# Two-layer gated cross-attention and feed-forward kernel: the value product of each head with high and low parts side by side, projection groups moved between slots, the last batch's tail reordered

**Profiler page.** The page is one execution under the profiler, slowest core; times in us unless marked ns, Lnnn a source line. Parts: engine busy times, 40 slices in busy tenths (PEclk is TensorE's granted clock), DMA queues, the critical chain, the costliest instruction groups (busy, mean ns, idle before and its releaser), DMA issues. The chain is left out here.

```text
span 1100.8 us, 22305 instructions
## 1 busy us (share of the span) xinstructions
PE 1033.6 (94%) x7055; PEld 954.9 (87%) x7055; DVE 803.6 (73%) x2017; ACT 715.5 (65%) x1853; POOL 517.7 (47%) x628
## 2 busy tenths in 40 slices
PE   5899999999999999999999999999998768889995
PEld 4899899999999999999999999999997758879983
DVE  4657786868787777778786868787777765866665
ACT  4655767676766767676767676766766545646650
POOL 3413246455454645454546455554644224574450
PEclk9999999999999999999999999999999889989997
DMA  5432122222323232222222222222123522354379
GB/s 180 112 111 54 44 57 68 57 65 61 81 56 84 55 79 67 74 62 52 70 59 68 55 68 61 58 57 68 50 46 103 177 63 81 124 159 159 134 209 289
DMA packets 79840, 98.46 MB, mean 89 GB/s; under 512 B 14939, under 2 KB 71901, under 8 KB 79728
## 3 DMA queue, kind: packets, MB, share of 16 engines
q1 hardware_dynamic: 70400, 80.08, 27.2%
q0 software_dynamic: 8784, 16.96, 4.5%
q10 hardware_dynamic: 544, 0.00, 0.0%
HBM read 41.98 MB, written 23.03 MB: 59 GB/s over the span
## 5 line engine op out<-in xcount | busy, mean ns | idle before, releaser
L942 POOL TENSOR_TENSOR prob<-prob,rinv 112x750 f32<-112x750 f32 x128 | 184.3, 1440 | 244.0 <-DVE rinv L1614 243.7
L1032 ACT ACTIVATE prob<-ps_s,negmax 112x375 f32<-112x375 f32 x256 | 144.2, 571 | 59.6 <-DVE negmax L1608 56.8
L1621 DVE TENSOR_TENSOR pT_lo<-ps_pt,pT_hi 125x672 fp32r<-125x672 f32 x128 | 108.5, 848 | 62.5 <-ACT pT_hi L1169 62.5
L1712 PE MATMUL ps_kv<-ctxT_hi,wkv 128*128 128x376 f32 x512 | 138.4, 351 | 2.1 <-DVE v_lo L1281 1.2
L1608 DVE TENSOR_REDUCE negmax<-ps_s 112x2 f32<-112x750 f32 x128 | 119.0, 929 | 3.1 <-PE ps_s L1960 3.0
L1712 PE MATMUL ps_kv<-wkv,ctxT_hi 128*125 128x512 f32 x384 | 110.6, 410 | 1.1 <-DVE k_low L1277 0.2
L1022 ACT ACTIVATE v_hi<-ps_kv 125x512 fp32r<-125x512 f32 x96 | 57.4, 597 | 80.1 <-PE ps_kv L1712 80.0
L1970 PE MATMUL ps_pt<-ident,prob 112*125 112x112 f32 x768 | 103.8, 271 | 2.3 <-POOL prob L942 2.3
L901 POOL DMA_INDIRECT places<-ysb,place_i x72 | 71.8, 997 | 70.8 <-ACT ysb L1105 60.0
L1169 ACT ACTIVATE pT_hi<-ps_pt 125x672 fp32r<-125x672 f32 x128 | 93.6, 732 | 6.1 <-PE ps_pt L1970 0.4
L1970 PEld LDWEIGHTS ps_pt<-ident,prob 112*125 112x125 f32 x768 | 94.3, 189 | 2.6 <-POOL prob L942 2.5
(11 more groups left out here) (312 smaller groups left out, 2707.3 us busy)
## 6 DMA issues: line engine op xcount, KB each, us to landing
kx<-k_low SPq DMA_DIRECT2D x256, 94.0 KB, 2.2
xg<-rows_by_expert SPq DMA_DIRECT2D x72, 128.0 KB, 2.1
qx_hi<-qx_hi SPq DMA_DIRECT2D x64, 112.0 KB, 2.3
zb<-places SPq DMA_DIRECT2D x16, 448.0 KB, 14.7
ctx_in<-in_ctx SPq DMA_DIRECT2D x16, 375.0 KB
stage_w<-in_L_ffn_mlp_w SPq DMA_DIRECT2D x16, 256.0 KB, 5.0
arena<-in_L_ffn_mlp_w SPq DMA_DIRECT2D x16, 256.0 KB, 6.0
stage_w<-in_L_xattn_w_kv SPq DMA_DIRECT2D x4, 512.0 KB, 9.3
```

What stands on the lines that cost most here:

```text
L942: e_prob.done(eng.tensor_tensor(prob[0:TQ, p % 2, :, :], prob[0:TQ, p % 2, :, :], rinv[:, 2 * p:2 * p + 2].unsqueeze(2).broadcast_to([TQ, ...
L1032: e_exp.done(eng.activation(prob[0:TQ, p % 2, half, :], S[0:TQ, half, 0:SK], ACT.Exp, bias=negmax[:, h:h + 1], accum_out=rowsum[:, h:h + 1]))
L1621: e_pt_lo.done(eng.tensor_tensor(pT_lo[:, :, :, :].rearrange("p h k t -> p h (k t)"), PT[0:KEYT, :, 0:NKEY * TQ], pT_hi[:, :, :, :].bitcas ...
L1712: last = eng.matmul(out_, lhs(i, k), rhs(j, k), start=(n == 1), stop=(n == KT * len(PASSES)))
```

**Starting point.**

| | before |
|---|---|
| median of 3 runs | 1103.94 us (1101.07 to 1105.6) |
| profiled execution: time, span | 1102.55 us, 1100.8 us |
| TensorE matmul busy | 1033.6 us (94%) |
| VectorE busy | 803.6 us (73%) |
| ScalarE busy | 715.5 us (65%) |
| GpSimd busy | 517.7 us (47%) |
| mean granted clock of TensorE | 0.982 of full speed |

**Computes.**

```python
# layer 0, cross attention
xn = layernorm(x); q = xn @ w_q; k, v = split(context @ w_kv)   # 16 heads x 64, 375 keys
attn = softmax(einsum('bqhd,bkhd->bhqk', q * 64**-0.5, k))
out = einsum('bhqk,bkhd->bqhd', attn, v)                        # the value product
x = x + tanh(g) * tanh(gate) * (out @ w_out + b_out)
x = x + tanh(g) * fft_mix(layernorm(x))                         # layer 0, feed-forward
x = x + tanh(g) * single_head_attention(layernorm(x), context)  # layer 1, attention
x = x + tanh(g) * top4_of_16_experts(rmsnorm(x))                # layer 1, feed-forward
```

**Change tried.** The value product takes one matmul for each head and block of keys: its stationary operand holds the head's 64 high and 64 low columns of the values side by side, its moving operand the high and the low half of the transposed probabilities (2 x 112 columns), so that six matmuls of 224 columns per pair give all four products of the parts, low x low too, in four blocks for each head. ScalarE copies out the high x low block and, for both heads in one instruction, the low x high block; VectorE adds this to the high x high block (two instructions of 64 x 112), and GpSimd adds the two sums (128 x 112) into `oT`. Values are written in the new layout. The next pair's product waits for VectorE's addition. Besides, the slots of the projection groups (`KV_AT`), of the first norm, of routing, of the last batch's tail steps, of the turned expert weights (`ON_KV`) and of the expert tiles are set anew; two of the four loads of the first weight are issued later, by ScalarE's queue; `base_row` and `xm` become one buffer.

```diff
--- before.py
+++ after.py
-ON_KV = {0: 7, 1: 7, 2: 11, 3: 13, 4: 14, 5: 16, 6: 17, 8: 18, 11: 20, 12: 20, 13: 20, 14: 21}
+ON_KV = {0: (7, 7), 1: (8, 8), 2: (11, 11), 3: (13, 13), 4: (14, 14), 5: (16, 16), 6: (17, 17), 8: (18, 18), 11: (19, 20), 12: (20, 20), 13: (20, 20), 14: (21, 21)}
 ON_S = {7: 16, 9: 17, 10: 19, 15: 20}
 LOAD_AT = {4: 9, 5: 10, 6: 12, 7: 12}
 S_USE = {n: i for i, n in enumerate(ON_S)}
 S_AT = {at: n for n, at in ON_S.items()}
-TILE_SLOTS = [22, 22, 23, 24, 24, 25, 26, 27, 29, 30, 30, 31, 32, 32, 32, 34, 34, 35, 35, 37, 37, 37, 38, 41,
-              41, 41, 43, 44, 45, 45, 47, 47, 48, 50, 51, 51, 51, 51, 51, 51, 51, 52]
+TILE_SLOTS = [22, 22, 24, 25, 25, 26, 26, 27, 28, 30, 31, 31, 32, 32, 32, 34, 34, 35, 35, 37, 37, 37, 38, 40, 41, 41, 43, 44, 45, 45, 47, 47, 48, 50, 50, 51, 51, 52, 52, 52, 52, 52]
...
-        v_hi = t("v_hi", [128, NKEY, INNER], F32R)
-        v_lo = t("v_lo", [128, NKEY, INNER], F32R)
+        vx = t("vx", [128, NKEY, NH, 2, DH], F32R)
         prob = t("prob", [128, 2, 2, SK])
-        pT_hi = t("pT_hi", [KEYT, 2, NKEY, TQ], F32R)
-        pT_lo = t("pT_lo", [KEYT, 2, NKEY, TQ], F32R)
+        pTx = t("pTx", [KEYT, 2, 2, NKEY, TQ], F32R)
+        pT_hi, pT_lo = (pTx[:, n, :, :, :] for n in range(2))
...
-        base_row = t("base_row", [TQ, D])
...
+        base_row = xm = t("xm", [TQ, D])
...
+        o_sum = t("o_sum", [64, 2, TQ])
+        o_add = t("o_add", [128, TQ])
...
+        e_o_act, e_o_sum = event("e_o_act", NP), event("e_o_sum", NP)
...
+        v_heads = vx[:, :, :, :, :].rearrange("p k h j d -> p k j h d")
+        O_ALL = OT[:, 0:4 * TQ].rearrange("p (h j t) -> p h j t", h=2, j=2)
...
-        KV_AT = (("v", 1, 0), ("x", 0, -5), ("k", 2, 1), ("q", 0, -3), ("r", 0, 36), ("k", 7, 10),
-                 ("v", 3, 6), ("q", 1, 3), ("v", 4, 9), ("c", 0, -5), ("c", 1, -4), ("k", 5, 7),
-                 ("k", 0, -3), ("v", 2, 2), ("e", 0, 39), ("k", 4, 5), ("v", 5, 10), ("k", 6, 9),
-                 ("k", 3, 3), ("k", 1, -1), ("v", 0, -1))
-
-        KV_ONCE = [("w", 2 * n + half, B - 1, at) for n, at in ON_KV.items() for half in range(2)]
+        KV_AT = (('k', 6, 8), ('k', 1, -1), ('k', 5, 7), ('v', 1, 0), ('v', 4, 7), ('v', 0, -1), ('k', 2, 1), ('k', 4, 5), ('x', 0, -5), ('e', 0, 40), ('k', 7, 10), ('q', 1, 3), ('c', 1, -4), ('q', 0, -3), ('k', 3, 3), ('c', 0, -5), ('v', 2, 1), ('r', 0, 36), ('k', 0, -3), ('v', 3, 6), ('v', 5, 10))
+
+        KV_ONCE = [("w", 2 * n + half, B - 1, at) for n, ats in ON_KV.items() for half, at in enumerate(ats)]
         KV_ONCE += [("n", 0, PLANNED[0], 39), ("o", 0, PLANNED[0], 51), ("l", 0, PLANNED[0], 56),
                     ("n", 0, PLANNED[1], 39), ("o", 0, PLANNED[1], 46), ("p", 0, PLANNED[1], 48),
                     ("l", 0, PLANNED[1], 50)]
-        AT_LN, AT_XN, AT_XB0 = -10, -8, 3
-
-        T_EARLY = ((0, 20, 20), (1, 22, 21), (6, 29, 27), (8, 30, 28), (9, 32, 30), (10, 34, 30))
-        T_LATE = ((2, 22, 21), (3, 24, 23), (4, 25, 24), (5, 26, 25), (7, 29, 27))
+        AT_LN, AT_XN, AT_XB0 = -8, -6, 3
+        KV_AT_X = min(at for kind, _, at in KV_AT if kind == "x")
+        NORMED = ((20, True), (23, False))
+        COMPARE, RANK, ROUTE, STATS_OF = (35, False), (35, False), 35, 0
+
+        T_EARLY = ((0, 20), (1, 22), (3, 24), (6, 29), (8, 30))
+        T_LATE = ((2, 22), (4, 25), (5, 26), (7, 29), (9, 31), (10, 33))
+        LAST_EARLY = ((0, 20), (1, 21), (6, 27), (8, 28), (9, 30), (10, 30))
+        LAST_LATE = ((2, 21), (3, 23), (4, 24), (5, 25), (7, 27))
...
-            for n, half in ((0, 0), (2, 1), (1, None), (3, None)):
+            for n, half in ((0, 0), (2, 1)):
                 load(w_kv_part(w_kv_in, n), w_kv_part(wide(w_kv), n), ld_wkv[n])
-                if half is not None:
-                    load(wq[:, :, half * 512:(half + 1) * 512], wide(w_q)[:, :, half * 512:(half + 1) * 512], ld_wq[half])
+                load(wq[:, :, half * 512:(half + 1) * 512], wide(w_q)[:, :, half * 512:(half + 1) * 512], ld_wq[half])
...
-                        eng.wait_ge(kv_dve, KV_LO[KV_USE["e", 0, tb.off - 1] + 1])
+                        eng.wait_ge(f_base, 16 * tb.off)
+                    else:
+                        eng.wait_ge(s_b2, 1)
...
+                for p in range(NP):
+                    st = due(g, AT_O[p] + 1)
+                    if st:
+                        e_o_sum.wait_ge(eng, st, p + 1)
+                        e_oT.done(eng.tensor_tensor(oT[:, p, :], oT[:, p, :], o_add[:, :], ALU.add))
...
-                    ins = eng.activation(v_hi[0:KEYT, n % NKEY, n // NKEY * 512:(n // NKEY + 1) * 512],
-                                         bank[0:KEYT, :], ACT.Copy)
+                    heads = slice(n // NKEY * NP, (n // NKEY + 1) * NP)
+                    ins = eng.activation(v_heads[0:KEYT, n % NKEY, 0, heads, :],
+                                         bank[0:KEYT, :].rearrange("p (h d) -> p h d", d=DH), ACT.Copy)
...
+                if g == AT_SPLIT[0]:
+                    for n in (1, 3):
+                        eng.dma_start(w_kv_part(w_kv_in, n), w_kv_part(w_kv.rearrange("(k p) n -> p k n", p=128), n)
+                                      ).then_inc(ld_wkv[n], 16)
...
+                            e_o_sum.wait_ge(eng, st, p)
+                            eng.activation(o_sum[:, :, :], O_ALL[64:128, :, 0, :], ACT.Copy)
                             for half in range(2):
-                                rows_ = slice(64 * half, 64 * half + 64)
-                                last = eng.activation(oT[rows_, p, :], OT[rows_, half * TQ:(half + 1) * TQ],
+                                last = eng.activation(oT[64 * half:64 * half + 64, p, :], O_ALL[0:64, half, 1, :],
                                                       ACT.Copy)
-                            e_oT.done(last)
+                            e_o_act.done(last)
...
-                    at = slice(n // NKEY * 512, (n // NKEY + 1) * 512)
-                    ins = eng.tensor_tensor(v_lo[0:KEYT, n % NKEY, at], bank[0:KEYT, :],
-                                            v_hi[0:KEYT, n % NKEY, at].bitcast(F32), ALU.subtract)
+                    heads = slice(n // NKEY * NP, (n // NKEY + 1) * NP)
+                    ins = eng.tensor_tensor(v_heads[0:KEYT, n % NKEY, 1, heads, :],
+                                            bank[0:KEYT, :].rearrange("p (h d) -> p h d", d=DH),
+                                            v_heads[0:KEYT, n % NKEY, 0, heads, :].bitcast(F32), ALU.subtract)
...
+            def norms(g, end):
+
+                for n, (at, late) in enumerate(NORMED):
+                    tb = also(g, at, 20 + 2 * n)
+                    if tb and end == (late or tb is BATCH[B - 1]):
+                        e_rs_t.wait_ge(eng, tb, n + 1)
+                        normed(tb, n)
+
+            def compare(tb):
+
+                e_tl.wait_ge(eng, tb, 11)
+                e_tl_dve.done(eng.tensor_tensor(gl[:, :], TL[0:TQ, 0:NE], gbrow[0:TQ, :], ALU.add))
+                e_tl_dve.wait_ge(eng, tb, TL_READ[10][1])
+                e_gmax.done(eng.tensor_reduce(rs[:, 0:1], gl[:, :], AX.X, ALU.max, negate=True))
+                g_j = gl[:, :].unsqueeze(1).broadcast_to([TQ, NE, NE])
+                g_e = gl[:, :].unsqueeze(2).broadcast_to([TQ, NE, NE])
+                ct(eng.tensor_tensor(cmp_b[:, :, :], g_j, g_e, ALU.is_equal))
+                ct(eng.tensor_tensor(cmp_a[:, :, :], g_j, g_e, ALU.is_gt))
+
+            def rank(tb):
+
+                ct.wait_ge()
+                ct(eng.tensor_tensor(cmp_b[:, :, :], cmp_b[:, :, :], earlier[0:TQ, :, :], ALU.mult))
+                ct.wait_ge()
+                ct(eng.tensor_tensor(cmp_a[:, :, :], cmp_a[:, :, :], cmp_b[:, :, :], ALU.add))
+                ct.wait_ge()
+                ct(eng.tensor_reduce(rk[:, 0, :], cmp_a[:, :, :], AX.X, ALU.add))
+                ct.wait_ge()
+                e_seen.wait_ge(eng, tb, 0)
+                e_mask.done(eng.tensor_scalar(mask[:, :], rk[:, 0, :], TOPK - 0.5, None, ALU.is_lt))
+
+            def routing(g, end):
+
+                for (at, late), last, work in ((COMPARE, 34, compare), (RANK, 35, rank)):
+                    tb = also(g, at, last)
+                    if tb and end == (late and tb is not BATCH[B - 1]):
+                        work(tb)
+
+            def add_blocks(g):
+
+                for p in range(NP):
+                    st = due(g, AT_O[p] + 1)
+                    if st:
+                        e_o_act.wait_ge(eng, st, p + 1)
+                        e_oT.wait_ge(eng, st, p)
+                        for half in range(2):
+                            last = eng.tensor_tensor(o_add[64 * half:64 * half + 64, :], O_ALL[0:64, half, 0, :],
+                                                     o_sum[:, half, :], ALU.add)
+                        e_o_sum.done(last)
...
-                for n, at, last_at in T_EARLY:
-                    tb = also(g, at, last_at)
-                    if tb:
```

(61 more changed lines are left out.)

**Effect.** Change in run time: +1.1%.

The changed kernel takes 1115.56 us (median of 10 runs, 1113.92 to 1116.98) against 1103.89 us for the kernel before: a ratio of 1.011, 95% interval 1.0094 to 1.0126. The profiled executions have spans of 1100.8 us before and 1115.6 us after.

A forecast was written before the change was run, and what follows sets the result against it. The prediction took TensorE to bound the kernel in the middle batches: 1104 us, less 42 for matmuls, plus 6 for waits, less 3 for the moved order, made 1065 us, range 1049 to 1083.

The forecast's parts named there:

- TensorE bound the middle batches: In the middle batches, TensorE's matmuls are busy 523 of 528 us; work taken off there shortens the path directly.
- The saving per matmul: In each pair's value product, three of nine matmuls go at 0.11 us each: 384 matmuls, 42 us of TensorE time.
- The size of the added work: Behind the value product: VectorE additions 0.27 us each (69 us), ScalarE copy 0.35 us (45 us), GpSimd addition 0.25 us (32 us).
- What the added work costs: In the middle stretch, VectorE at about 87% and ScalarE at about 78% give TensorE waits of some 6 us.
- The rival: Next pair's product waits for VectorE, 0.4 us late at 128 pairs: 51 us, about 1113 us; chance of slower 0.03.
- The moved order: Moved groups, deferred loads and new tail order add no work and save 3 us, mostly in the end stages.

**Why the prediction was wrong.**

**The main cause.** The change took 384 matmuls off TensorE, about 43 us at 0.112 us each (the median distance between their starts), and it still made the kernel 1.1% slower (1115.56 against 1103.89 us), because TensorE, once relieved, waits for VectorE and ScalarE, and the new work behind the product lengthens just those waits: between 282 and 810 us, the stretch of the middle batches, TensorE's listed waits (its idle time that the profile puts down to a wait) went from 3.2 to 26.5 us. With the moved order alone the kernel took 1096.98 us; with the order and the six matmuls, and no new work behind them, 1076.96 us; with ScalarE's third copy or VectorE's additions besides (and GpSimd's), 1094.1 and 1093.64 us; with all, 1115.56 us. So the order gained about 7 us, the relief of TensorE 20 us of its 43, and the work behind the product gave back 39 us.

**TensorE bound the middle batches: right, but only just.** Between 282 and 810 us its matmuls were busy for 523 of 528 us, and it waited for 3.2 us. The prediction went on to say that work taken off TensorE shortens the path directly, as long as the other engines keep up. That is the step that failed first: with the moved order, 2.7 us per batch taken off and nothing added, a middle batch (the mean distance from one batch's first scores to the next one's, third to fourteenth batch) went from 51.24 to 49.91 us, and the listed waits of TensorE in that stretch rose from 3.2 to 13.7 us. The next limit, the work of the other engines in its order, lay about 1.3 us behind: 9.5 of the 13.7 us were waits for VectorE and ScalarE, 4.2 us for GpSimd's normalisation.

**The saving per matmul: right.** Forecast were 0.11 us each, 42 us in all; the starts are 0.11 us apart before as after.

**The size of the added work: right for two engines, too small for GpSimd.** Estimated were 0.27 us for an addition on VectorE, 0.35 us for the copy on ScalarE and 0.25 us for GpSimd's addition; measured 0.261, 0.355 and 0.425 us. The Trainium skill, "VectorE: DVE Perf Modes", section "The TRN2 errata", gives (N + 151) / 0.96 ns for an fp32 two-input addition of N columns, which it found to hold at 512 and 2048 columns. At 112 columns that makes 274 ns, an estimate; the 261 ns of this trace are 5% less.

**What the added work costs: wrong, the largest miss.** The prediction set 6 us for waits in all, because VectorE would be at about 87% and ScalarE at about 78% of the middle stretch, "still below TensorE". The shares came out nearly so (445 and 407 of 528 us, 84% and 77%), and the waits cost some 3.6 us in each middle batch, about 58 us over 16 batches: 52.18 us measured, against the 51.24 us of the moved order alone less the 2.7 us of matmuls. Of the 3.6 us, 1.4 us come from the relief itself, 1.1 us from the copy and 1.1 us from the additions (each measured with GpSimd's addition in place). A share of 84% is an average; in the order of one batch there are places where TensorE needs a result for which VectorE has just begun the addition. At the head of a batch TensorE waited 1.05 us for the low part of the keys (`k_low`), which VectorE made behind ScalarE's copies, its own additions and the low part of the probabilities; before the change it had waited 0.19 us there. The Trainium skill, "Perfetto Trace Analysis", section "Optimizing Scalar/DVE Operations", knows the case of a ScalarE or VectorE that is not saturated but makes bubbles on other engines; this trace agrees, with 12.7 us of TensorE's waits for `k_low` at a VectorE share of 84%. Breaking up instructions, which that section names as a way out, was not tried.

**The rival: its time was right by luck, its mechanism was not.** The prediction's strongest way to the other side, 1113 us, let the next pair's product wait for VectorE's addition, 0.4 us at each of 128 pairs. In the changed kernel that wait does not appear among TensorE's waits; that the time came within 3 us of the measured one is chance. The wait appears when the same additions are put later in VectorE's order, behind the low parts: 24.0 us of such waits, and 1175.17 us. In the change itself the additions come early enough for the product and so too early for the low parts and `k_low`.

**The moved order: sign right, size too small.** 3 us were expected of it, mostly in the end stages; alone it took the kernel to 0.9934 of the time before (0.9899 to 0.9969), about 7 us, and in its profile the larger part, 5.3 us, is in the 13 middle batches. In the old order the new product cost 26 us (1130.99 against 1104.91 us, 53.40 us per middle batch). The start of the program became longer, not shorter: with the change the third batch begins 2.3 us later than before, with the order alone 3.6 us later. The mean granted clock up to there was 0.99 before and 0.96 in both; over some 134 us that is an estimated 4 us of full-speed time, enough for the delay if TensorE sets the pace there, which is not shown. Which of the moved loads and slots makes the difference was not tried. The end from the last batch's first scores takes 302.2 instead of 296.4 us, at the same mean granted clock of 0.94. With the order alone it takes 292.2 us (clock 0.96), with the matmuls alone 293.8, without VectorE's additions 294.4 and without the third copy 294.8 us: so it is long only where the copy and the full additions stand together. Why stays open, and each of these is a single execution.

**What to carry to other kernels.**

A bound engine that is 99% busy says how much it does, not how far behind the next limit lies: before work is moved off it, look at one period in order and ask how late each result that it waits for may come. Work moved to in-order engines costs by where it stands in their order, not by their mean load, and it may have no good place: of the two places tried here, the additions held up one consumer in the early one and another in the late one. Where work is moved from the bound engine, a kernel with the relief alone, the new work left out, tells at once how much there is to win (here 20 of 43 us).

**What the runs showed of the hardware.**

- An fp32 addition on VectorE from PSUM and SBUF takes 0.261 us for 112 columns and 0.144 us for one, so that more than half of a short one does not depend on its length; cutting work out of it saves little.
- GpSimd's addition of 128 x 112 took 0.425 us, while its product of 112 x 750 takes 1.44 us: time in proportion to the columns (0.22 us) would have been half of it.
